# One tile in sixteen of a graph layer's gather made by column sums on VectorE and ScalarE

## The chip, the cores and the metric

The program runs on one core of a Trainium2 chip. The metric is the device time of one execution in microseconds, the median of three runs. The engines are named as the profile names them: PE is TensorE (PEld its weight loads), DVE is VectorE, ACT is ScalarE, POOL is GpSimd, SP is SyncE; a q behind a name (SPq, DVEq) marks instructions of the engine's sequencer, which are not counted as busy.

## The reference, cut to what matters

```
# x (12500, 64), src and dst (200000,), edge_attr_41 (200000, 41); dst is sorted
total_edge = concatenate([x[src], x[dst], edge_attr_41], axis=-1)
f = sigmoid(bn(total_edge @ W1.T + b1, g1, bt1))     # bn: over all 200000 edges
h = f * softplus(bn(f, g2, bt2))
agg = segment_sum(h, dst, num_segments=12500)
y = layernorm(x + x + bn(agg, g3, bt3))              # bn over the nodes, layernorm over 64
```

## The kernel before, in words

The kernel has four stages, and the change is in the first. That stage computes z = total_edge @ W1.T + b1 for all edges, stores it, and collects its mean and variance. Before its loop it projects all nodes twice on PE: q_table holds x times the dst part of W1 (plus b1), p_table holds x times the src part.

The 200,000 edges are cut into 195 groups of 2 x 512 edges and one ragged group. A group's z is a 128x512 tile: rows 0 to 63 are the 64 features of its first 512 edges, rows 64 to 127 those of the other 512. Four sets of buffers serve the groups in turn (slot s is the group's number modulo 4; four groups are a turn).

For one group the engines do this. SP (`load`, L313) waits for z of four groups before, stores that group's `near_one` tile, spreads the dst numbers of the group two places back over 84 partitions (`spread_dst`, L306), and loads the edge features and twice 84 rows of q_table, whose first row it reads from SBUF into a register (L330). VectorE (`group`, L580) compares the spread dst with node numbers to make a 0/1 tile (`into_z`, L584), then waits for z of this group, copies the eight columns of src indices of the group four places ahead (`indices`, L516), takes statistics of z (L601) and makes `near_one` for stage three (L576). POOL (`gather`, L370) waits for those indices and for z of four groups before, and starts eight indirect DMAs, each of which fetches 128 rows of p_table (4 tiles of 128 edges, 2 halves). PE (`group`, L426) multiplies the 0/1 tile and the edge features with q rows and weights (L423), waits for the gathered rows, and adds them by four 128x128 matmuls with the identity (L456). ScalarE copies z from PSUM and stores it (L494 to L497).

From group 160 on, `fetch_ahead` (L291) lets SP bring 20 chunks of finished z (768 KB each) back into SBUF, one with each group, for stage two: eight into the space of `agg`, twelve into `s_all`. Both spaces are otherwise free during the loop, but for small parts of `s_all`.

In stage three VectorE already reads numbers from SBUF into registers, six by one instruction (L934), and adds to places of `agg` that these registers name (L908).

Of the kernel before, what the change touches and what calls it, by code (L numbers as in the profile page):

```python
# [17 lines left out]
P = 128  # L18
# [17 lines left out]
BLOCKS = NODE_TILES // (2 * PAIRS)  # L36
PARTS_OF_BLOCK = [slice(0, 4), slice(4, PAIRS)]

E_ROWS = P - WIN
# [67 lines left out]

def build(nc, xt, x_nodes, src_t, src_r, dst_t, dst_r, dst_h, dst_hr, e_main, e_ragged,
          x, w_dst, w_src, w_edges, b1, g1, bt1, g2, bt2, g3, bt3, out):
    ctx = ExitStack()  # L110
    with ctx:
# [57 lines left out]
        with stage:  # L169
            def sb(name, shape, dt=F32):  # L170
                return stage.enter_context(nc.sbuf_tensor(name, shape, dt))

            S = 4
            src_idx = sb("src_idx", [P, GROUPS, 2 * TILES], I32)
# [56 lines left out]
            q_stored = sem("q_stored")  # L231
            projected, q_biased = sem("projected"), sem("q_biased")
            p_projected, p_copied, p_stored = sem("p_projected"), sem("p_copied"), sem("p_stored")
            dst_cast, lows, bases_out, bases_in, flag_set = (sem(n) for n in ("dst_cast", "lows", "bases_out", "bases_in", "flag_set"))
# [18 lines left out]
            summed_up = sem("summed_up")  # L253

            blk = stage.enter_context(nc.Block())

            @blk.sync
            def _(sp):
# [33 lines left out]
                def fetch_ahead(n):  # L292


                    c = C_SLOTS + n
                    for s in range(S):
                        sp.wait_ge(z_stored[s], 16 * (-(-((c + 1) * CHUNK - s) // S)))
                    sp.dma_start(early[n] if n < EARLY else s_in[n - EARLY], chunk_of(c)).then_inc(z_ahead, 16)

# [13 lines left out]

                def load(g, s, size, general):
                    if isinstance(g, int) and FETCH_AT <= g < FETCH_AT + EARLY + C_SLOTS:
                        fetch_ahead(g - FETCH_AT)
                    after(sp, z_ready, g - S + 1)
                    if not isinstance(g, int) or g >= S:
                        store_near(g - S, s)
                    if general:  # L320
                        spread_dst(g, s, size)
                    elif not isinstance(g, int) or g >= S:
                        spread_dst(g - D_LAG, (s - D_LAG) % S, FULL)
                    if size is FULL:
                        sp.dma_start(e_in[s], e_main[bass.ds(g, 1)].rearrange("a r h w -> (a r) h w")).then_inc(loaded[s], 16)
                    else:
                        sp.dma_start(e_in[s][:, :, 0:size.half], e_ragged).then_inc(loaded[s], 16)
                    if not general:
                        for h in range(2):
                            base = sp.value_load(base_s[:, bass.ds(g * 2 + h, 1)], min_val=0, max_val=N_PAD - WIN)  # L330
                            sp.dma_start(q_in[s][:, h, :], q_table[bass.ds(base, WIN), :]).then_inc(q_loaded[s], 16)
                    else:
                        with sp.Fori(0, WINDOWS) as w:
                            sp.wait_ge(win_used, g * WINDOWS + w + 1)
                            sp.dma_start(qw_in[:], q_table[bass.ds(w * WIN, WIN), :]).then_inc(win_loaded, 16)

                def all_groups(general):
                    if not general:
                        for g in range(S - D_LAG):
                            spread_dst(g, g, FULL)  # L340
                    for g in range(S):
                        load(g, g, FULL, general)
                    with sp.Fori(1, FETCH_AT // S) as i:
                        for s in range(S):
                            load(i * S + s, s, FULL, general)
                    for g in range(FETCH_AT, GROUPS):
# [22 lines left out]
            def _(gp):  # L369
                def gather(g, s, size, table):  # L370
# [20 lines left out]
                for g in range(S):  # L391
                    gather(g, g, FULL, x)
                gp.wait_ge(p_stored, 16 * BLOCKS)
                with gp.Fori(1, R_TURN) as i:
                    for s in range(S):
                        gather(i * S + s, s, FULL, p_table)
                for g in range(R_TURN * S, GROUPS):
                    gather(g, g % S, FULL, p_table)
                gather(GROUPS, R_SLOT, RAGGED, p_table)

            @blk.tensor
            def _(pe):
# [22 lines left out]

                def group(g, s, turn, size, general):  # L426
                    w = size.half
# [6 lines left out]
                    else:  # L434
# [7 lines left out]
                    pe.wait_ge(gathered[s], turn * 2 * TILES * 16 + 2 * size.tiles * 16)  # L442

# [10 lines left out]
                    else:  # L454
                        for t in range(size.tiles):
                            mm = pe.matmul(z_ps[s % 2][:, t * size.tile:(t + 1) * size.tile], edges(t), eye, start=False, stop=(t == size.tiles - 1))  # L456
                    mm.then_inc(z_ready, 1)

                def all_groups(general):
                    rounds(pe, GROUPS, S, lambda g, s, turn: group(g, s, turn, FULL, general))  # L460
                    group(GROUPS, R_SLOT, R_TURN, RAGGED, general)
                    pair_sums(pe, fold, tmp, pair, aggr, paired)
# [10 lines left out]
            def _(act):  # L473
# [24 lines left out]

                def rows_and_z(g, s, turn, size):
                    if isinstance(g, int) and g < S:  # L500
                        copy_rows(g, s, size)
                    copy_z(g, s, turn, size)
                rounds(act, GROUPS, S, lambda g, s, turn: rows_and_z(g, s, turn, FULL))
                rows_and_z(GROUPS, R_SLOT, R_TURN, RAGGED)
                act.preload_act_table_set("sqrt_and_others")
# [7 lines left out]
            def _(v):  # L513
# [65 lines left out]

                def group(g, s, turn, size, general, more):  # L580
                    v.wait_ge(d_loaded[s % 2], 16 * (2 * turn + s // 2 + 1))
# [5 lines left out]
                    else:  # L587
# [7 lines left out]
                        v.wait_ge(win_hot, g * WINDOWS + WINDOWS)  # L595
                        v.sem_inc(hot_ready, 1)
                    if more:
                        v.wait_ge(z_ready, g + 1)
                        indices(g + S, s)
# [3 lines left out]
                def all_groups(general):  # L603
                    for g in range(S):
                        group(g, g, 0, FULL, general, True)
                        near_of(g, g, 0)
                    with v.Fori(1, GROUPS // S - 1) as i:
                        for s in range(S):
                            group(i * S + s, s, i, FULL, general, True)
                            near_of(i * S + s, s, i)  # L610

# [635 lines left out]
```

## Time and profile before

| | |
|---|---|
| runs | 2882.35, 2884.71, 2880.54 us, median 2882.35 |
| the profiled execution | 2878.08 us, span of its instructions 2876.3 us |
| stage one | 0 to 2347 us; its loop over groups from 85 to 2343 us |
| busy in the span | POOL 1743.0 us (61%), PE 1096.6 (38%), DVE 957.9 (33%), ACT 581.8 (20%) |
| POOL's gathers from p_table | 1532, 943 ns each on average |
| DMA | 393.95 MB, mean 137 GB/s |

A row of the groups of instructions gives line, engine, operation, the tiles it writes and reads, its shapes and count; then the time busy in us and the mean of one in ns; then the idle time of the engine just before these instructions and what ended most of it. A row of the order of time gives start and duration in us, engine, line, operation and tiles; in brackets the idle time before it. The ends of matmuls are modelled. "remote" and "issue" mean that the profile names no instruction that ended a wait.

### The profile page before, as it was taken

How to read it: one execution, taken by the hardware profiler on the slowest of the kernel's cores; microseconds unless marked ns; L12 is line 12 of the kernel's file. 1: busy time of each engine (PE TensorE's matmuls, PEld its weight loads, DVE VectorE, ACT ScalarE, POOL GpSimd, SP SyncE). 2: the span in 40 equal slices, each digit the busy share in tenths (PEclk: the TensorE clock that was granted, in tenths of full speed). 3: DMA queues.
4: the chain of work that ended last, by engine and by line, in shares of the span. 5: the costliest groups of instructions: out<-in, count | busy, mean ns of one | idle time of the engine just before them, and what ended most of it. 6: DMA issues, size and time to landing. Idle time of an engine off the chain costs nothing. (4 is left out here: it accounts for less than half of the span.)

```text
span 2876.3 us, 27646 instructions
## 1 busy us (share of the span) xinstructions
PE 1096.6 (38%) x6592; PEld 666.0 (23%) x6592; DVE 957.9 (33%) x1765; ACT 581.8 (20%) x547; POOL 1743.0 (61%) x1678
## 2 busy tenths in 40 slices
PE   3333333332333333333333333333333320387777
PEld 3111111111111111111111111111111110366663
DVE  2122212121222122221221222221222249799895
ACT  1000000000000000000000000000000038799984
POOL 4566666666666666666666666666666630476764
PEclk8555655555565555556555555555565555699998
DMA  6343433343443334433433333346553429688742
GB/s 200 110 117 99 119 103 106 96 120 95 113 113 104 112 101 115 110 114 98 111 109 109 106 108 108 106 138 183 172 160 110 111 77 381 222 274 263 259 138 90
DMA packets 256468, 393.95 MB, mean 137 GB/s; under 512 B 80304, under 2 KB 132982, under 8 KB 256118
## 3 DMA queue, kind: packets, MB, share of 16 engines
q1 hardware_dynamic: 176114, 284.24, 30.7%
q0 software_dynamic: 50048, 51.30, 9.9%
q10 hardware_dynamic: 30240, 57.64, 5.4%
q8 instruction: 28, 0.46, 0.1%
q14 instruction: 38, 0.31, 0.0%
HBM read 297.82 MB, written 95.17 MB: 137 GB/s over the span
## 5 line engine op out<-in xcount | busy, mean ns | idle before, releaser
L377 POOL DMA_INDIRECT rows<-p_table,idx x1532 | 1445.0, 943 | 828.9 <-issue 505.6
L423 PE MATMUL z_ps<-into_z,with_w 128*64 128x512 f32 (+1 forms) x784 | 381.3, 1072 | 1497.0 <-issue 1056.9
L516 DVE COPY idx<-src_idx 128x8 int32 (+1 forms) x195 | 34.0, 176 | 1636.3 <-remote 1186.8
L494 ACT ACTIVATE z_sb<-z_ps 128x512 f32<-128x512 f32 x196 | 116.7, 596 | 2115.3 <-remote 1458.5
L423 PEld LDWEIGHTS z_ps<-into_z,with_w 128*64 128x64 f32 x784 | 56.7, 200 | 1553.5 <-issue 1116.1
L456 PEld LDWEIGHTS z_ps<-ident,rows 128*128 128x128 f32 x1532 | 334.8, 323 | 304.7 <-issue 304.7
L456 PE MATMUL z_ps<-ident,rows 128*128 128x128 f32 x1532 | 386.0, 431 | 0.0
L845 POOL TENSOR_TENSOR h_buf<-h_buf,s_all 128x1536 f32<-128x1536 f32 x66 | 223.4, 3432 | 91.8 <-ACT h_buf L819 91.8
L584 DVE TENSOR_TENSOR into_z<-d_in,node_ps 84x1024 f32<-84x1024 f32 x196 | 236.0, 1204 | 32.8 <-DMA d_in<-dst_f 31.5
L601 DVE BATCH_NORM_STATS2 stats<-z_sb 128x512 f32 (+1 forms) x196 | 135.7, 693 | 132.4 <-issue 67.0
L856 PE MATMUL sum_ps<-near,h_rows 128*64 128x84 f32 x3128 | 152.3, 244 | 50.4 <-DVE agg L908 42.0
L856 PEld LDWEIGHTS sum_ps<-near,h_rows 128*64 128x64 f32 x3128 | 128.3, 139 | 76.2 <-issue 68.8
L916 DVE COPY h_rows<-turn_ps 128x512 f32<-128x512 f32 x196 | 129.7, 687 | 14.4 <-PE turn_ps L866 10.4
L866 PE MATMUL turn_ps<-ident,h_buf 128*128 128x128 f32 (+1 forms) x782 | 108.2, 292 | 26.1 <-POOL h_buf L845 26.0
L831 ACT ACTIVATE h_buf<-s_all,bn 128x1536 f32<-128x1536 f32 x66 | 108.1, 1639 | 0.1
L715 DVE BATCH_NORM_STATS2 stats<-s_all 128x6 f32<-128x512 f32 (+1 forms) x171 | 102.0, 676 | 0.5 <-ACT s_all L690 0.3
L866 PEld LDWEIGHTS turn_ps<-ident,h_buf 128*128 128x128 f32 (+1 forms) x782 | 91.4, 149 | 33.4 <-POOL h_buf L845 13.2
L908 DVE TENSOR_TENSOR agg<-agg,sum_ps 64x84 f32 x392 | 93.5, 238 | 15.2 <-PE sum_ps L856 7.5
L819 ACT ACTIVATE h_buf<-h_buf 128x1536 f32<-128x1536 f32 x66 | 96.9, 1468 | 2.1
L576 DVE TENSOR_TENSOR near_one<-q_ps,rel 128x336 f32<-128x336 f32 x195 | 95.7, 491 | 0.0
L690 ACT ACTIVATE s_all<-s_all,bn 128x1536 f32<-128x1536 f32 x57 | 92.2, 1663 | 11.8 <-DMA s_all<-edge_mem 11.8
L812 ACT ACTIVATE s_all<-s_all,bn 128x1536 f32<-128x1536 f32 (+1 forms) x54 | 84.1, 1636 | 0.1
(129 smaller groups left out, 493.9 us busy)
## 6 DMA issues: line engine op xcount, KB each, us to landing
s_all<-edge_mem SPq DMA_DIRECT2D x110, 768.0 KB, 6.7
d_in<-dst_f SPq DMA_DIRECT2D x195, 336.0 KB
edge_mem<-z_sb ACTq DMA_DIRECT2D x195, 256.0 KB
into_z<-e_main SPq DMA_DIRECT2D x195, 176.0 KB
near_mem<-near_one SPq DMA_DIRECT2D x195, 168.0 KB
near<-near_mem SPq DMA_DIRECT2D x65, 504.0 KB, 4.5
rows<-p_table,idx POOLq DMA_INDIRECT x1532
with_w<-q_table SPq DMA_DIRECT2D x392, 21.0 KB
```

Of the source, the lines that this page charges most:

```text
L377: gp.indirect_dma_start(out=rows[s][0:size.tile, t, h, :], out_offset=None, in_=table, in_offset=bass.IndirectOffsetOnAxis(ap=idx[s][0:siz ...
L423: mm = pe.matmul(z_ps[s % 2][h * F:(h + 1) * F, 0:w], which(h)[0:height], into_z[s][0:height, h, 0:w], start=first, stop=False)
L456: mm = pe.matmul(z_ps[s % 2][:, t * size.tile:(t + 1) * size.tile], edges(t), eye, start=False, stop=(t == size.tiles - 1))
L494: act.activation(z_sb[s][:, 0:size.half], z_ps[s % 2][:, 0:size.half], ACT.Copy).then_inc(z_copied, 1)
L584: v.tensor_tensor(hot[s][:, :, 0:size.half], d_in[s % 2][:, :, 0:size.half], node_col[0:WIN, bass.ds(g * 2, 2)].rearrange("p (h a) -> p h ...
L601: v.bn_stats(stats[:, bass.ds(g, 1), :].rearrange("p a k -> p (a k)"), z_sb[s][:, 0:size.half]).then_inc(z_counted, 1)
L715: ins = v.bn_stats(stats[:, bass.ds(c * CHUNK + k, 1), :].rearrange("p a k -> p (a k)"), s_in[s][:, k, :])
L831: act.activation(m.cols(h_buf[m.slot % H]), m.cols(s_in[m.slot]), ACT.Exp, scale=bn2[:, 0:1], bias=bn2[:, 1:2]).then_inc(raised, 1)
L845: gp.tensor_tensor(m.cols(h_buf[m.slot % H]), m.cols(h_buf[m.slot % H]), m.cols(s_in[m.slot]), ALU.mult).then_inc(h_ready, 1)
L856: mm = pe.matmul(sum_ps[k][h * F:(h + 1) * F, 0:WIN], h_rows[m.slot % 2][0:n.tile, k, t, h * F:(h + 1) * F], hots[0:n.tile, h * n.tiles + ...
L866: mm = pe.transpose(turn_of(m, k)[0:m.size.tile, t, :], h_buf[m.slot % H][:, k, t * m.size.tile:(t + 1) * m.size.tile], ident[:])
L916: v.tensor_copy(h_rows[m.slot % 2][:, k][at], turn_of(m, k)[at]).then_inc(rows_ready, 1)
```

## The change

In turns 3 to 42 (`HAND`), the last tile of slot 3's group, 128 edges of each half, is no longer gathered. Instead a 128x128 tile `xh` of transposed node features is made column by column: column j is the sum of a column of `low_table` (x transposed in rows 0 to 63, zeros below) and one of `high_table` (zeros, and x transposed in rows 64 to 127), at the two source nodes' numbers. PE then multiplies `xh` with `w_rows`, the src weights for both halves, in place of the fourth identity matmul.

The 128 columns are spread over the four groups of a turn, 32 to a group: 20 by VectorE additions, 12 by ScalarE activations with the other column as bias. The numbers come from a list of 64 per group, which SP loads into `hand_idx`; VectorE reads it into registers in two lists of 20, ScalarE in one of 24. In a group VectorE makes its columns behind the compare and ahead of the wait for z, ScalarE ahead of its copy of z; in the diff the first `gather_by_hand` is ScalarE's, the second VectorE's. Each of these lists begins at a multiple of 16 bytes.

The two tables (each 128x12544) are loaded by 32 transfers in groups 4 to 11, into the spaces of `s_all` and `agg`. For this the fetches of finished chunks begin at group 175 instead of 160, after the last column is made. The loops of all engines are split into three: turns before, with, and after the columns; PE, POOL and VectorE count the gathers of slot 3 accordingly.

```diff
+SLOTS = 4
+BY_DVE, BY_ACT = 20, 12
+HAND = range(3, 43)
+PIECES = 16
...
+            low_table = s_all[:].rearrange("p s k w -> p (s k w)")[:, 0:N_PAD]
+            high_table = agg
+            hand_idx = [sb(f"hand_idx{s}", [1, 2 * P // S], I32) for s in range(S)]
+            xh = sb("xh", [P, P])
...
-            FETCH_AT = GROUPS // S * S - 32
+            FETCH_AT = HAND.stop * S + D_LAG + 1
...
+                def tiles_by_dma(self, s, size=FULL):
+                    return size.tiles - (1 if self.by_hand and s == S - 1 else 0)
...
+            def all_turns(eng, body, stop=R_TURN):
+                for s in range(S):
+                    body(s, s, 0, EARLIER)
+                for turns in (EARLIER, WITH_HAND, LATER):
+                    if turns.by_hand:
+                        eng.wait_ge(tables_in, 2 * PIECES * 16)
+                    with eng.Fori(max(turns.first, 1), min(turns.stop, stop)) as i:
+                        for s in range(S):
+                            body(i * S + s, s, i, turns)
...
+                def load_tables(n):
+                    if n == 0:
+                        sp.wait_ge(p_stored, 16 * BLOCKS)
+                        sp.wait_ge(places_made, 2)
+                    w = N_PAD // PIECES
+                    for table, x_t in ((low_table, x_low), (high_table, x_high)):
+                        sp.dma_start(table[:, n * w:(n + 1) * w], x_t[:, n * w:(n + 1) * w]).then_inc(tables_in, 16)
+                def load_hand(s, turn):
+                    part = WITH_HAND.part(s, turn)
+                    sp.wait_ge(by_dve, part)
+                    sp.wait_ge(by_act, part)
+                    sp.dma_start(hand_idx[s][:], hand_src[bass.ds(turn, 1), s]).then_inc(hand_loaded[s], 16)
...
+                    if isinstance(g, int) and S <= g < S + PIECES // 2:
+                        load_tables(2 * (g - S))
+                        load_tables(2 * (g - S) + 1)
...
+                    if hand_turn is not None:
+                        load_hand(s, hand_turn)
...
-                    for t in range(size.tiles):
+                    for t in range(tiles):
                         for h in range(2):
                             j = h * size.tiles + t
                             gp.indirect_dma_start(out=rows[s][0:size.tile, t, h, :], out_offset=None, in_=table,
...
+                        by_dma = turns.tiles_by_dma(s, size)
+                        for t in range(by_dma):
                             mm = pe.matmul(z_ps[s % 2][:, t * size.tile:(t + 1) * size.tile], edges(t), eye, start=False, stop=(t == size.tiles - 1))
+                        if by_dma < size.tiles:
+                            pe.wait_ge(by_dve, turns.part(s, turn) + S)
+                            pe.wait_ge(by_act, turns.part(s, turn) + S)
+                            mm = pe.matmul(z_ps[s % 2][:, by_dma * P:], w_rows[:], xh[:], start=False, stop=True)
...
+                def gather_by_hand(s, turn):
+                    act.wait_ge(hand_loaded[s], 16 * (turn - HAND.start + 1))
+                    act.sem_inc(bumps, 1)
+                    _, places = nc.values_load_multi_w_load_instructions(
+                        hand_idx[s][:, 2 * BY_DVE:], engines=[mybir.EngineType.Activation], min_val=0, max_val=N_NODES - 1,
...
+                    for j in range(BY_ACT):
+                        col = s * P // S + BY_DVE + j
+                        ins = act.activation(xh[:, col:col + 1], low_table[:, bass.ds(places[2 * j], 1)], ACT.Identity,
+                                             bias=high_table[:, bass.ds(places[2 * j + 1], 1)])
+                    ins.then_inc(by_act, 1)
...
+                def gather_by_hand(s, turn):
+                    v.wait_ge(hand_loaded[s], 16 * (turn - HAND.start + 1))
+                    v.sem_inc(bumps, 1)
+                    for first in range(0, BY_DVE, BY_DVE // 2):
+                        _, places = nc.values_load_multi_w_load_instructions(
+                            hand_idx[s][:, 2 * first:2 * first + BY_DVE], engines=[mybir.EngineType.DVE], min_val=0, max_val=N_NODES - 1,
...
+                        for j in range(BY_DVE // 2):
+                            col = s * P // S + first + j
+                            ins = v.tensor_tensor(xh[:, col:col + 1], low_table[:, bass.ds(places[2 * j], 1)],
+                                                  high_table[:, bass.ds(places[2 * j + 1], 1)], ALU.add)
+                    ins.then_inc(by_dve, 1)
```

## Rows read from the trace of the kernel before

**Rows 1.** The page: busy time of the engines, and one row of its DMA issues.
```profile
PE 1096.6 (38%) x6592; PEld 666.0 (23%) x6592; DVE 957.9 (33%) x1765; ACT 581.8 (20%) x547; POOL 1743.0 (61%) x1678
...
s_all<-edge_mem SPq DMA_DIRECT2D x110, 768.0 KB, 6.7
```

**Rows 2.** Groups of instructions of POOL, 217 to 2094 us.
```profile
L377 POOL DMA_INDIRECT rows<-p_table,idx x1285 | 1212.2, 943 | 666.5 <-issue 427.1 <-DVE idx L516 239.4
```

**Rows 3.** A window: length; PE, PEld, DVE, ACT, POOL busy; clock, DMA share, GB/s.
```profile
217.00:2094.00 1877.00, 623.32 (x1920) 325.43 (x1920) 385.94 (x640) 95.42 (x161) 1210.77 (x1285) 0.57 0.41 114
```

**Rows 4.** Waits, 217 to 2094 us: us in total, times, longest.
```profile
DVE idx L516 <- remote: 1034.8, 90, 19.7
...
DVE idx L516 <- issue: 268.6, 53, 12.2
...
DVE idx L516 <- PE z_ps L456: 72.6, 17, 5.6
...
DVE into_z L584 <- DMA d_in<-dst_f: 27.0, 18, 2.7
```

**Rows 5.** Order of time, 1010 to 1048 us.
```profile
1014.28 2.08 PE L456 MATMUL z_ps<-ident,rows 128*128 128x128 f32 x8
...
1019.94 0.94 POOL L377 DMA_INDIRECT rows<-p_table,idx  x1 [0.31 <-issue]
...
1024.28 0.17 DVE L516 COPY idx<-src_idx 128x8 int32 x1 [11.96 <-remote]
...
1029.23 2.08 PE L456 MATMUL z_ps<-ident,rows 128*128 128x128 f32 x8
...
1031.47 0.17 DVE L516 COPY idx<-src_idx 128x8 int32 x1 [4.20 <-PE z_ps L456]
...
1036.63 2.08 PE L456 MATMUL z_ps<-ident,rows 128*128 128x128 f32 x8
...
1044.05 0.94 POOL L377 DMA_INDIRECT rows<-p_table,idx  x1 [0.30 <-issue]
...
1045.93 0.17 DVE L516 COPY idx<-src_idx 128x8 int32 x1 [11.26 <-issue]
```

**Rows 6.** Order of time, 2315 to 2344 us.
```profile
2320.81 0.90 POOL L377 DMA_INDIRECT rows<-p_table,idx  x1 [0.30 <-issue]
...
2325.42 0.60 ACT L494 ACTIVATE z_sb<-z_ps 128x512 f32<-128x512 f32 x1 [10.69 <-remote]
...
2332.44 0.60 ACT L494 ACTIVATE z_sb<-z_ps 128x512 f32<-128x512 f32 x1 [6.42 <-PE z_ps L456]
```

**Rows 7.** Views by line, L934 and L908: count, ns min/median/max, first and last start.
```profile
L934 DVEq TENSOR_LOAD <-base_c x66: 530/808/840, 2491.7 to 2808.5; - x66
...
L908 DVEq FUSED_REGOPS  x392: 53/55/71, 2497.2 to 2810.3; - x196
```

**Rows 8.** Order of time, 6 to 19 us: VectorE and POOL.
```profile
6.10 0.39 DVE L516 COPY idx<-src_idx 128x8 int32<-128x8 int32 x4 [6.10 <-DMA src_idx<-src_t]
...
9.93 1.68 POOL L377 DMA_INDIRECT rows<-x,idx  x1 [0.30 <-issue]
...
10.00 1.49 DVE L523 CAST s_all<-s_all 78x2560 f32<-78x2560 int32 x1 [3.51 <-DMA dst_ri<-dst_hr]
...
18.16 0.94 POOL L377 DMA_INDIRECT rows<-x,idx  x1 [0.30 <-issue]
...
18.16 0.18 DVE L535 TENSOR_TENSOR low_r<-low_r 2x1 f32<-2x1 f32 x1
```

**Rows 9.** Windows before and with the fetch of chunks.
```profile
1490.00:1958.00 468.00, 155.34 (x480) 80.95 (x480) 96.67 (x161) 23.98 (x41) 301.87 (x320) 0.57 0.42 116
1958.00:2192.00 234.00, 78.32 (x240) 40.75 (x240) 48.18 (x81) 12.25 (x21) 150.96 (x160) 0.56 0.55 162
```

**Rows 10.** Groups of instructions by form, of 128x1.
```profile
L1183 DVE TENSOR_TENSOR tmp<-tmp 128x1 f32<-128x1 f32 x3 | 0.5, 158 | 0.1
...
L1114 ACT ACTIVATE tmp<-tmp 128x1 f32<-128x1 f32 x1 | 0.2, 203 | 0.7 <-DVEq L1189 0.7
```

More of the change, by code:

```diff
@@ L253, in build, with __init__, gathered, part @@
             summed_up = sem("summed_up")
+            class Turns:
+                def __init__(self, first, stop, by_hand, before):
+                    self.first, self.stop, self.by_hand, self.before = first, stop, by_hand, before
+                def tiles_by_dma(self, s, size=FULL):
+                    return size.tiles - (1 if self.by_hand and s == S - 1 else 0)
+                def gathered(self, s, turn, size=FULL):
+                    done = self.before[s] + (turn - self.first) * 2 * self.tiles_by_dma(s)
+                    return 16 * (done + 2 * self.tiles_by_dma(s, size))
+                def part(self, s, turn):
+                    return (turn - self.first) * S + s + 1
+            def following(first, stop, by_hand, turns=None):
+                before = [0] * S
+                if turns:
+                    before = [turns.before[s] + (turns.stop - turns.first) * 2 * turns.tiles_by_dma(s) for s in range(S)]
+                return Turns(first, stop, by_hand, before)
+            EARLIER = following(0, HAND.start, False)
+            WITH_HAND = following(HAND.start, HAND.stop, True, EARLIER)
+            LATER = following(HAND.stop, R_TURN, False, WITH_HAND)
+            HAND_DONE = (len(HAND) + 1) * S
+            def all_turns(eng, body, stop=R_TURN):
[7 more added lines that the diff above has]
+                            body(i * S + s, s, i, turns)
             blk = stage.enter_context(nc.Block())
@@ L340, in all_groups @@
                             spread_dst(g, g, FULL)
[L341 to L343 removed]
+                    for g in range(HAND.start * S):
+                        load(g, g % S, FULL, general)
+                    with sp.Fori(HAND.start, HAND.stop) as i:
                         for s in range(S):
[L345 to L346 removed]
+                            load(i * S + s, s, FULL, general, i)
+                    for g in range(HAND.stop * S, GROUPS):
                         load(g, g % S, FULL, general)
@@ L369, in _, with gather @@
             def _(gp):
-                def gather(g, s, size, table):
+                def gather(g, s, size, table, tiles):
                     gp.wait_ge(idx_ready, g + 1)
@@ L391, in _ @@
                 for g in range(S):
-                    gather(g, g, FULL, x)
+                    gather(g, g, FULL, x, TILES)
                 gp.wait_ge(p_stored, 16 * BLOCKS)
-                with gp.Fori(1, R_TURN) as i:
-                    for s in range(S):
-                        gather(i * S + s, s, FULL, p_table)
+                for turns in (EARLIER, WITH_HAND, LATER):
+                    with gp.Fori(max(turns.first, 1), turns.stop) as i:
+                        for s in range(S):
+                            gather(i * S + s, s, FULL, p_table, turns.tiles_by_dma(s))
                 for g in range(R_TURN * S, GROUPS):
-                    gather(g, g % S, FULL, p_table)
-                gather(GROUPS, R_SLOT, RAGGED, p_table)
+                    gather(g, g % S, FULL, p_table, TILES)
+                gather(GROUPS, R_SLOT, RAGGED, p_table, T_TILES)
             @blk.tensor
@@ L424, in window, with group @@
                     return mm
-                def group(g, s, turn, size, general):
+                def group(g, s, turn, turns, size, general):
                     w = size.half
@@ L441, in group @@
                             window(s, w, lambda h: with_w_all, WIN, False).then_inc(win_used, 1)
-                    pe.wait_ge(gathered[s], turn * 2 * TILES * 16 + 2 * size.tiles * 16)
+                    pe.wait_ge(gathered[s], turns.gathered(s, turn, size))
                     def edges(t):
@@ L603, in all_groups, with full @@
                 def all_groups(general):
[L604 to L610, printed above, removed]
+                    def full(g, s, turn, turns):
+                        group(g, s, turn, FULL, general, True, turn if turns.by_hand else None)
+                        near_of(g, s, turn)
+                    v.sem_inc(by_dve, S)
+                    all_turns(v, full, GROUPS // S - 1)
                     v.wait_ge(z_counted, COUNTED)
```

41 lines of the change are left out of this document (30 added, 11 removed).

## The prediction

> **What bounds the kernel now.** I read the page's table of engines first, then the groups of instructions, the windows and the waits of the stretch that the change touches, and last the order of time inside two of its groups. No engine is full: the busiest is POOL with 61% of the span [rows 1]. The edited loop runs from turn 3 to turn 42, which is 160 groups; the stretch from 217 to 2094 us holds them, 1877 us or 11.73 us a group [rows 3]. In it POOL starts eight gathers a group. One takes 0.943 us and the next follows 0.30 us later, so a group costs POOL 10.0 us [rows 2, 5]. The other 1.7 us are pauses: POOL waits for the indices that VectorE copies once z of four groups before is done, 239.4 us by name and a part of the 427.1 that have none [rows 2].
>
> The waits say that this is not a plain queue behind POOL. VectorE's copy of the indices waits for z in every group. 70 of these waits (53 and 17) last 4.9 us on average; 90 last 11.5 us, and their end is put down to nothing that the profile shows [rows 4]. The order of time shows both kinds [rows 5]. TensorE's matmuls of one group are recorded as over at 1016.36 us, but z is seen by VectorE only at 1024.28, after POOL's last gather of its list ended at 1020.88. The next z is seen at 1031.47, 0.16 us after its matmuls. The one after it is recorded as over at 1038.71 and seen at 1045.93, again after POOL's list ended (1044.99). Once POOL has issued its last gather, at 2320.81, one late z comes at 2325.42, and the next follows it after 7.0 us [rows 6]. So a z is held back while POOL issues and let go near the end of a list of eight, and a group without such a hold takes 7.2 us (1024.28 to 1031.47). Why it is held, these rows don't say. I read the stretch as bound by POOL's lists: the end of a list lets z go, z lets the next list start.
>
> **The change part by part.**
>
> *Fewer gathers.* In each of 40 turns one list has six gathers instead of eight: 80 gathers at 0.943 + 0.30 us, 99.8 us less on POOL [rows 2, 5]. By the reading above this lies on the path. Bounds: 0 if lists don't set the pace; 117 us if each gather also takes its share of the pauses with it (11.73 us by 8, times 80) [rows 3].
>
> *Columns on VectorE.* Each group adds two loads of 20 indices into registers and 20 additions of 128x1. A load of registers takes 0.530 us at the shortest (the list of two of the last chunk) and 0.808 for six, so 0.07 us a value, and 20 values 1.79 us [rows 7]. An addition of 128x1 takes 0.158 us alone [rows 10]; four small copies in a row end within 0.39 us, 0.073 us for each one more [rows 8]; an operand whose place is in a register needs an instruction of 0.055 us on the sequencer [rows 7], and here there are two. A column is thus between 0.073 us and 0.158 + 0.11 = 0.27 us; I take 0.2, as two addresses and the push of the addition itself don't overlap on one sequencer. Two loads and 20 columns: 3.58 + 4.0 = 7.6 us a group (5.0 to 9.0). VectorE is busy 2.41 us a group now [rows 3], so its group becomes 10.0 us (7.5 to 11.4), below 11.73.
>
> The columns stand between the compare for a group and the wait for its z. In a held group they lie inside the 11.5 us wait and cost nothing. In the 70 others the cover is some 4.9 us; if the first load runs beside the compare, 7.6 - 1.8 - 4.9 = 0.9 us are too late, and 2.7 us if it doesn't. Behind them on VectorE wait the copy of the indices (POOL has a whole list to issue before it needs them, so nothing), the statistics and the next compare, and with that the next z. The next z is mostly a held one, whose matmuls are over 4.5 to 6.3 us before the list ends (1016.36 against 1020.88; 1038.71 against 1044.99) [rows 5]; a list of six takes 2.5 us off that, and 2 to 3.8 us of cover remain. Uncovered, it would be 70 x 0.9 to 2.7 = 63 to 190 us; I charge 25.
>
> *Columns on ScalarE.* 24 values in one load (0.53 + 22 x 0.07 = 2.1 us by VectorE's rate) and 12 activations at 0.203 us [rows 10]: 4.5 us, where ScalarE is busy 0.6 us a group [rows 3]. The shortest group of 7.2 us hides it. 0; without cover at most 160 x 0.5.
>
> *The fourth slot.* Its z waits for both engines' columns, then for one more 128x128 matmul pair; three tiles' matmuls remain of four, so TensorE's work is the same (2.08 us for eight [rows 5]). In a group without hold z comes 1 to 3 us later; 40 groups, 70 in 160 of them not held: 17 to 50 us, less the same cover. I charge 10, between 0 and 50.
>
> *Tables.* 32 transfers of 401 KB, 12.8 MB, go through SP's queue ahead of the loads of groups 4 to 11, 1.6 MB a group. The kernel before does something like it: 20 chunks of 768 KB in groups 160 to 179, and there 20 groups take 234 us, 11.7 us each, as the 40 before them do (468 us), while the DMA rate goes from 116 to 162 GB/s [rows 9]. Twice the rate has no row; 0 to 8 x 5 us (a transfer of 768 KB lands in 6.7 us [rows 1]); I take 5. These fetches move to groups 175 to 194 and cost nothing where they were; the last is issued some 30 us before the stage ends: 0, up to 10.
>
> *SP's queue.* Each group adds two waits and one transfer of 256 bytes, behind the spread of dst and ahead of the edge features and two rows of q. The waits are over by then: the same slot's z, and VectorE's work behind the columns, were waited for just before. The next spread comes later, and the compare already waits 27.0 us in all for it [rows 4]. Half as much again to double: 10 to 30 us, I take 15.
>
> Sum: -100 + 25 + 0 + 10 + 5 + 15 = -45 us. The profiled execution took 2878.08 us, its span 2876.3; the median of the three runs is 2882.35. 2882.35 - 45 = 2837 us.
>
> *A rule against the change.* A short addition of VectorE with two SBUF operands begins with a gather at 18.16 us; it takes 0.18 us, and the gather keeps its 0.94; the long cast at 10.00 us does stretch a gather from 0.94 to 1.68 [rows 8]. The Trainium skill (SBUF — State Buffer, section "SBUF: two separate sides") has an exclusive lock there: VectorE with two SBUF inputs and GpSimd share a port pair, and who comes second blocks for the other's whole instruction. The long cast agrees, the short addition doesn't show it; it has two lanes, and it is only one. By the rule VectorE's columns would run only between gathers, as in the second rival.
>
> **The rivals.**
>
> 1. *z is held for a time of its own, not until the list ends (slower).* For it: the two holds shown last 7.9 and 7.2 us after the matmuls, though their lists ended 4.5 and 6.3 us after them [rows 5], and after the very last gather z still took 3.7 us [rows 6]. Against: the held z follow a list's end, and holds vanish with POOL's gathers. Then six gathers in place of eight give nothing back (0), and what VectorE does too late is no longer covered: 70 x 0.9 to 2.7 us (middle 126), the fourth slot 30, SP 15, tables 5: +176 us, 3058; with half of it covered 2970. It decides from the point where VectorE's columns end later than z would: 4.9 us after the compare.
>
> 2. *VectorE's columns become the bound (slower).* From 11.73 - 2.41 = 9.3 us of columns a group on, each further us costs 160 us. If columns fit only into the 0.30 us between gathers, one to two in 1.25 us, 20 take 12.5 to 25 us: +1000 us and more. If a column merely takes 0.4 us (waits for POOL now and then), 3.6 + 8 + 2.41 = 14.0 us a group, +2.3 x 160 = +365 us, 3247. For it: the stretched gather and cast [rows 8]. Against: the unstretched addition there.
>
> 3. *Gain and cost meet.* 25 us become 80 and the rest stays: about +10 to -5 us, 2877 to 2892.
>
> **How the numbers follow.** I give the forecast 0.50, the first rival 0.27, the second 0.13, the third 0.10. Within 0.2% (5.8 us, what the runs of this kernel can tell apart) is 0.08 of it, most of the third. Faster: 0.50 and a little of the third, 0.51; slower: 0.27 + 0.13 + 0.01 = 0.41. The forecast's own range: from 2882 - 117 + 5 = 2770 to 2872, where the terms of 25, 10 and 15 become 1.7 times as large. The whole range goes up to 3050 to take in most of the first rival and leaves out the second: 2770 to 3050.
>
> **What would show it.** In the profile after: 1484 gathers instead of 1564, still 0.94 us each and 0.30 apart; VectorE some 3 us busier a group, with 3200 additions of 128x1; the groups of the stretch at about 11.4 us. Right on POOL: z still seen after the end of a list, and the list of six followed by an earlier z. The first rival: POOL's pauses grow by 2.5 us a turn or more and groups become longer than 11.73 us. The second: the index copy no longer waits for z at all, and VectorE's columns fill its group; gathers above 0.95 us or columns above 0.2 us would show the shared port. The prediction is wrong if the stretch becomes longer than 1877 us.

## The result, and the profile after

The changed kernel takes 3043.56 us (median of 8 runs, 3036.3 to 3045.76), where the kernel before took 2884.33 (median of 8 runs). The ratio to the kernel before is 1.0549, interval 1.0538 to 1.0561: slower by 158 us, where 45 us faster was forecast. The profiled execution took 3037.78 us. The page's engines, and three of its groups of instructions (busy us, mean ns of one; idle time ahead of them and what ended it; L590 is ScalarE's columns, L690 VectorE's):

```profile
PE 1121.5 (37%) x6592; PEld 676.9 (22%) x6592; DVE 1428.1 (47%) x4965; ACT 975.6 (32%) x2467; POOL 1667.7 (55%) x1598
...
L451 POOL DMA_INDIRECT rows<-p_table,idx x1452 | 1369.6, 943 | 1069.7 <-DVE idx L616 636.4 <-issue 426.6 <-DVE idx L737 6.6
...
L690 DVE TENSOR_TENSOR xh<-s_all,agg 128x1 f32 x3200 | 465.5, 161 | 1005.6 <-issue 999.7
L590 ACT ACTIVATE xh<-s_all,agg 128x1 f32 x1920 | 394.1, 282 | 636.1 <-issue 635.9
```

The gathers are what was said: 1452 here and 32 of x, at 943 ns. So are the additions themselves, 161 ns. Ahead of them stand 1000 us that nothing in the profile accounts for. The same 160 groups as in [rows 3] now fill 226 to 2257 us; the window (length, then PE, PEld, DVE, ACT, POOL busy, clock, DMA share, GB/s):

```profile
226.00:2257.00 2031.00, 640.76 (x1920) 329.47 (x1920) 852.74 (x3820) 486.19 (x2068) 1133.92 (x1202) 0.55 0.36 99
```

2031 us against 1877 [rows 3], 12.69 us a group against 11.73: 154 us, all but a few of the loss. Groups of instructions in that window, POOL's and VectorE's copy of the indices (columns as above):

```profile
L451 POOL DMA_INDIRECT rows<-p_table,idx x1202 | 1133.9, 943 | 897.3 <-DVE idx L616 552.1 <-issue 345.3
```
```profile
L616 DVE COPY idx<-src_idx 128x8 int32 x160 | 31.9, 199 | 65.3 <-issue 27.8 <-PE z_ps L536 15.2 <-remote 13.9
```

POOL's busy time fell by 77 us and its idle time rose by 231 [rows 2, 3]. The rise is in waits for VectorE's copy of the indices, 552.1 against 239.4. And that copy, which waited 1376 us for z before [rows 4], waits 65: VectorE arrives last now. The order of time shows how (start, us, engine, line; in brackets the idle time before it):

```profile
1001.99 0.16 DVE L690 TENSOR_TENSOR xh<-s_all,agg 128x1 f32 x1 [1.24 <-issue]
...
1002.70 0.16 DVE L690 TENSOR_TENSOR xh<-s_all,agg 128x1 f32 x1 [0.56 <-issue]
...
1004.10 0.16 DVE L690 TENSOR_TENSOR xh<-s_all,agg 128x1 f32 x1 [1.24 <-issue]
...
1007.24 0.94 POOL L451 DMA_INDIRECT rows<-p_table,idx  x1 [0.30 <-issue]
...
1008.30 0.16 DVE L690 TENSOR_TENSOR xh<-s_all,agg 128x1 f32 x1 [1.24 <-issue]
1009.70 0.16 DVE L690 TENSOR_TENSOR xh<-s_all,agg 128x1 f32 x1 [1.24 <-issue]
1011.09 0.30 DVE L690 TENSOR_TENSOR xh<-s_all,agg 128x1 f32 x2 [1.23 <-issue]
1011.38 0.60 ACT L576 ACTIVATE z_sb<-z_ps 128x512 f32<-128x512 f32 x1 [11.20 <-remote]
...
1012.76 1.43 DVE L690 TENSOR_TENSOR xh<-s_all,agg 128x1 f32 x10 [1.37 <-issue]
1014.25 0.17 DVE L616 COPY idx<-src_idx 128x8 int32 x1
...
1015.28 0.94 POOL L451 DMA_INDIRECT rows<-p_table,idx  x1 [7.11 <-DVE idx L616]
```

While POOL gathers, columns start 0.70 or 1.40 us apart. Its last gather starts at 1007.24; 4 us later the slow steps end, and ten columns take 1.43 us. Only then comes the copy of the indices, for which POOL has waited 7.11 us. Of these, 3.2 us pass before z itself is there: POOL's list ended at 1008.18, and ScalarE's copy of this z starts at 1011.38. A z that comes some 3 us after the list is nothing new (1020.88 to 1024.28 in [rows 5]); the 2.9 us from there to the copy of the indices are new. The load and the address instruction of the columns are on VectorE's sequencer (count; ns min/median/max):

```profile
L685 DVEq TENSOR_LOAD <-hand_idx x320: 5/1349/2496, 213.5 to 2236.5; - x160
```
```profile
L690 DVEq FUSED_REGOPS  x3200: 4/69/1393, 214.9 to 2239.1; - x189
```

The slow steps were there before: SP's instructions in the kernel before, which no row of the prediction looked at, have a median of 0.15 us and reach 1.40 us. In the stretch of [rows 3], 537 of SP's 2155 register instructions (FUSED_REGOPS and MOVE, counted in the trace) take over 0.5 us. The row of L330:

```profile
L330 SPq FUSED_REGOPS  x704: 2/152/1400, 74.9 to 2325.3; - x176
```

### The profile page after: what moved, and what is told of

Same layout as the page of the kernel before. It is cut to its first block and busy times, and to the rows that moved or that the text cites. A ratio compares the mean times of both kernels' runs of the same rounds, so it can differ in the third digit from the quotient of the medians.

```text
span 3035.9 us, 39709 instructions
## 1 busy us (share of the span) xinstructions
PE 1121.5 (37%) x6592; PEld 676.9 (22%) x6592; DVE 1428.1 (47%) x4965; ACT 975.6 (32%) x2467; POOL 1667.7 (55%) x1598
## 3 DMA queue, kind: packets, MB, share of 16 engines
q0 software_dynamic: 47488, 48.67, 8.8%
## 5 line engine op out<-in xcount | busy, mean ns | idle before, releaser
L451 POOL DMA_INDIRECT rows<-p_table,idx x1452 | 1369.6, 943 | 1069.7 <-DVE idx L616 636.4
L690 DVE TENSOR_TENSOR xh<-s_all,agg 128x1 f32 x3200 | 465.5, 161 | 1005.6 <-issue 999.7
L590 ACT ACTIVATE xh<-s_all,agg 128x1 f32 x1920 | 394.1, 282 | 636.1 <-issue 635.9
L532 PEld LDWEIGHTS z_ps<-ident,rows 128*128 128x128 f32 (+1 forms) x1452 | 320.2, 324 | 306.5 <-issue 306.5
L532 PE MATMUL z_ps<-ident,rows 128*128 128x128 f32 (+1 forms) x1452 | 372.9, 435 | 0.0
L934 ACT ACTIVATE h_buf<-h_buf 128x1536 f32<-128x1536 f32 x66 | 96.9, 1468 | 2.1
```

Source lines behind the costliest of these rows:

```text
L451: gp.indirect_dma_start(out=rows[s][0:size.tile, t, h, :], out_offset=None, in_=table, in_offset=bass.IndirectOffsetOnAxis(ap=idx[s][0:siz ...
L590: ins = act.activation(xh[:, col:col + 1], low_table[:, bass.ds(places[2 * j], 1)], ACT.Identity, bias=high_table[:, bass.ds(places[2 * j ...
L690: ins = v.tensor_tensor(xh[:, col:col + 1], low_table[:, bass.ds(places[2 * j], 1)], high_table[:, bass.ds(places[2 * j + 1], 1)], ALU.add)
```

## The experiments

Ratios are to the kernel before on the same chip; 1% is 29 us. Each edit is to the changed kernel unless said otherwise, and is cut to its main lines.

**e1: no columns.**
```diff
   v.wait_ge(hand_loaded[s], 16 * (turn - HAND.start + 1))
-  _, places = nc.values_load_multi_w_load_instructions(...)
-  ins = v.tensor_tensor(xh[:, col:col + 1], ...)
-  ins.then_inc(by_dve, 1)
+  v.sem_inc(by_dve, 1)                    # ScalarE alike
-  mm = pe.matmul(z_ps[s % 2][:, by_dma * P:], w_rows[:], xh[:], start=False, stop=True)
+  mm = pe.matmul(z_ps[s % 2][:, by_dma * P:], w_rows[:], ident[:], start=False, stop=True)
```


> Left out: all 32 columns of every group and the loads of their places; TensorE multiplies the identity in place of the assembled tile. The six gathers of every fourth list, the tables, the moved fetches and SP's extra transfer stay. Theory A (while POOL issues gathers, each instruction on VectorE's and ScalarE's sequencers takes 0.70 us, so the columns overrun the group and POOL waits for its indices): with the columns gone nothing overruns, the fewer gathers come through, 80 x 1.24 us less than before: about 2785 to 2840 us. Theory B (VectorE's additions with two SBUF operands and POOL share a port): the same time. Theory C (z is held for a time of its own, so that six gathers give nothing back): 2880 to 2910 us.

Measured: 2798.66 us, 0.9716 (0.9693 to 0.9739). All of the loss is in making the columns, and six gathers do give time back; theory C, the first rival, falls.

**e2: fixed places.**
```diff
-  low_table[:, bass.ds(places[2 * j], 1)], high_table[:, bass.ds(places[2 * j + 1], 1)]
+  low_table[:, 2 * col:2 * col + 1], high_table[:, 2 * col + 1:2 * col + 2]
```


> The places are still loaded into registers, but every column is taken from a fixed place of the two tables: the same 3200 additions and 1920 activations with the same operands in SBUF, without the instructions that work out an address from a register. Theory A: a column costs at most one slow step of 0.70 us in place of two, and none if only the address instructions are slow; VectorE no longer overruns by much: 2790 to 2930 us, additions that follow each other 0.7 us or less apart while POOL issues. Theory B: the two SBUF operands are the same, so 3030 to 3050 us.

Measured: 2827.8 us, 0.9817 (0.9799 to 0.9835). The unused loads are not in this kernel either, as the trace shows. B falls: same operands, same gathers beside them, and only 1.0% above e1. The additions, and three of them in order of time while POOL gathers:

```profile
L690 DVE TENSOR_TENSOR xh<-s_all,agg 128x1 f32<-128x1 f32 x3200 | 289.0, 151 | 489.7 <-issue 488.9
```
```profile
1006.56 0.16 DVE L690 TENSOR_TENSOR xh<-s_all,agg 128x1 f32<-128x1 f32 x1 [1.25 <-issue]
...
1007.95 0.16 DVE L690 TENSOR_TENSOR xh<-s_all,agg 128x1 f32<-128x1 f32 x1 [1.23 <-issue]
1008.67 0.16 DVE L690 TENSOR_TENSOR xh<-s_all,agg 128x1 f32<-128x1 f32 x1 [0.56 <-issue]
```

Slow steps remain (489 us in all), 0.72 or 1.39 us from one column to the next, though each is a single instruction. So A's arithmetic, 0.70 us an instruction and two of them a column, is not what happens.

**e3: tables only.**
```diff
-  WITH_HAND = following(HAND.start, HAND.stop, True, EARLIER)
+  WITH_HAND = following(HAND.start, HAND.stop, False, EARLIER)   # no lists, no columns
```


> Eight gathers in every list and no columns, as in the kernel before; only the tables are loaded (12.8 MB in groups 4 to 11) and the 20 fetches are moved to groups 175 to 194. Theories A, B and C: 2884 to 2900 us. A fourth theory (the tables or the moved fetches cost most of the 159 us): 2980 us or more.

Measured: 2884.71 us, 1.0010 (0.9995 to 1.0025), as expected.

**e4: no gathers in the 160 groups.**
```diff
-  gather(i * S + s, s, FULL, p_table, turns.tiles_by_dma(s))
+  gather(i * S + s, s, FULL, p_table, 0 if turns.by_hand else TILES)
```


> Left out: all gathers of the 160 groups with columns (TensorE uses the rows left in the buffers); columns, loads and all else stay. Theory A: without gathers no slow steps; columns 0.14 us apart throughout, a group of 7.5 to 9.5 us, 2200 to 2540 us in all. Theory D (the long loop bodies starve the sequencers of instructions, whatever POOL does): columns 1.4 us apart in part as now, groups of 11 us or more, over 2750 us.

Measured: 2203.95 us, one run. The window of the 160 groups, and the columns:

```profile
207.40:1413.30 1205.90, 641.91 (x1920) 330.54 (x1920) 837.14 (x3821) 465.89 (x2067) 25.47 (x27) 0.57 0.41 134
```
```profile
L693 DVE TENSOR_TENSOR xh<-s_all,agg 128x1 f32 x3200 | 457.5, 159 | 280.5 <-issue 262.2
```

7.54 us a group, with all columns and loads in it. The idle time ahead of columns is 262 us where it was 1000: 737 us, 4.6 a group, are there only while POOL gathers. D, a cause in the loops themselves, falls.

**e7: plain transfers in place of the gathers.**
```diff
-  gp.indirect_dma_start(out=rows[s][...], in_=table, in_offset=...(ap=idx[s][...]))
+  gp.dma_start(rows[s][0:size.tile, t, h, :], table[P * (4 * s + t):P * (4 * s + t) + P, :])
```


> In the 160 groups POOL starts plain transfers in place of the gathers: as many, of the same 128 rows of 256 bytes into the same places, but of consecutive rows of p_table, without a list of indices. Columns, loads and all else stay. Theory A3 (the slow steps come of what POOL does to start an indirect transfer): no slow steps, groups of 7.5 to 9 us, 2200 to 2500 us. Theory A4 (they come of the many small packets of any such transfer): slow steps as now, 2900 to 3050 us.

Measured: 2204.98 us, one run. POOL's transfers and the columns:

```profile
L452 POOL DMA_DIRECT2D rows<-p_table x1200 | 634.6, 537 | 557.5 <-DVE idx L619 536.1 <-issue 21.4
...
L693 DVE TENSOR_TENSOR xh<-s_all,agg 128x1 f32 x3200 | 457.2, 159 | 287.2 <-issue 276.3
```

As many rows of the same size through the same queue (47488 packets and 48.67 MB in either kernel), and hardly a slow step: of SP's 2595 register instructions in the 160 groups 10 take over 0.5 us, in e4 8. So it is the indirect transfers that bring them, not the number or the size of the packets. The rows here are consecutive and a gather's are scattered, so e7 doesn't tell the start of an indirect transfer from the places that it reads.

**e5: loads kept, places fixed** but for the last column of each load.
```diff
+  at = [bass.ds(places[2 * j + k], 1) if j == BY_DVE // 2 - 1 else slice(2 * col + k, 2 * col + k + 1) for k in range(2)]
```


> As with fixed places, but the loads of the registers stay: only the last column of each load takes its two places from registers, all others are fixed. The kernel with fixed places had neither loads nor address instructions and took 2828 us. Theory A1 (of the 216 us between it and the changed kernel the address instructions are the larger part, each 0.70 us while POOL issues): 2840 to 2920 us. Theory A2 (the loads are the larger part: two of 1.35 us in every group, ahead of columns that would otherwise be over before the slow steps begin): 2940 to 3030 us.

Measured: 2835.84 us, 0.9847 (0.9830 to 0.9863). The loads alone (the trace has all 320 of VectorE's) add 0.3% to e2; A2 falls. What the changed kernel has beyond this one is an address instruction for nearly every column: 1.0549 against 0.9847, 202 us.

**e6: addresses kept, no loads.**
```diff
+  load_once()   # eight registers, ahead of the loop
-  bass.ds(places[2 * j], 1)
+  bass.ds(places_v[2 * j % 8], 1)
```


> Eight registers are loaded once, ahead of the loop; every column still takes both its places from registers, with its address instructions, but no group loads anything. Theory A1: 2920 to 3020 us. Theory A2: 2840 to 2920 us.

Measured: 2828.04 us, 0.9806 (0.9776 to 0.9835). It doesn't test what it was meant to: the trace has 160 address instructions in place of 3200, they were worked out ahead of the columns. It shows that an operand whose place is in a register costs no more than a fixed one.

**e9: another instruction for the address instruction.** To e5:
```diff
+  v.sem_inc(bumps, 1)       # ahead of each column; ScalarE alike
   ins = v.tensor_tensor(...)
```


> Fixed places with the loads kept (2836 us), and ahead of every column one increment of a semaphore that nothing waits for, in the place of the address instruction of the changed kernel: as many instructions on the sequencers as there, none of them an address. Theory A4 (while POOL issues gathers any instruction on a sequencer takes 0.70 us, whatever it does): 2980 to 3045 us. Theory A5 (only the working out of an address from a register is slow): 2835 to 2870 us.

Measured: 3085.2 us, 1.0604 (1.0584 to 1.0625), on a chip where the kernel before took 2908. The loss is back in full with increments that nobody waits for, and a little more than A4 allowed; A5 falls. An address instruction costs what it does as one more instruction on the sequencer: of the two kinds tried, an address and an increment, neither is cheaper.

**e14 and e15: one engine's columns alone.**
```diff
-  (VectorE's columns and loads)      # e14; ScalarE's in e15
+  v.sem_inc(by_dve, 1)
```


> VectorE's 20 columns and their loads are left out, ScalarE makes its 12 (TensorE multiplies the identity in place of the tile). Theory A: ScalarE, with one load and 0.6 us of other work in a group, hides nearly all of its columns: 2800 to 2830 us. Rival (ScalarE's columns, ahead of its copy of z, cost as much per column as VectorE's): 2870 to 2900 us.

Measured: 2856.59 us, 0.9848 (0.9830 to 0.9866): 1.3%, 38 us, above e1, between the two theories.

> ScalarE's 12 columns and their load are left out, VectorE makes its 20. Theory A: nearly all of the loss stays, 2980 to 3040 us. Rival: 2920 to 2960 us.

Measured: 3020.53 us, 1.0411 (1.0391 to 1.0431): 7.0%, 200 us, above e1. The two add up: 38 + 200 and e1's 0.9716 make 1.0543, the changed kernel's 1.0549.

**e8: 12 columns on VectorE, 20 on ScalarE.**
```diff
-BY_DVE, BY_ACT = 20, 12
+BY_DVE, BY_ACT = 12, 20
```


> 12 columns on VectorE and 20 on ScalarE in place of 20 and 12. Theory A: VectorE's columns set the pace and each takes 1.4 us while POOL issues, so 40% fewer of them give back about that share of the 245 us between the changed kernel and the one without columns: 2930 to 2980 us. Rival (ScalarE's columns, ahead of its copy of z, set the pace): 3050 us or more.

Measured: 2909.17 us, 1.0100 (1.0084 to 1.0117): faster than expected. 40% fewer columns on VectorE give back 54% of the 240 us.

**Where VectorE's cover ends.** The copy of the indices in the same 160 groups, in e1, e2, e5 and e9 (e8 has 581.8, e15 60.3):

```profile
L608 DVE COPY idx<-src_idx 128x8 int32 x160 | 28.6, 179 | 1126.7 <-remote 747.7 <-issue 239.3 <-PE z_ps L532 97.0
```
```profile
L616 DVE COPY idx<-src_idx 128x8 int32 x161 | 28.4, 176 | 386.0 <-issue 118.5 <-PE z_ps L532 106.5 <-remote 101.4
```
```profile
L617 DVE COPY idx<-src_idx 128x8 int32 x161 | 27.9, 174 | 218.3 <-PE z_ps L532 63.0 <-remote 60.1 <-PE z_ps L536 57.0
```
```profile
L618 DVE COPY idx<-src_idx 128x8 int32 x160 | 30.8, 192 | 49.2 <-issue 23.1 <-PE z_ps L536 15.8 <-PE z_ps L532 2.4
```

From e1 to e2 the columns use 741 us of this wait and cost 29 us. From e5 on there are 218 us left; 153 more go in the changed kernel, and that costs 202 us. VectorE's waiting covers its columns until it is used up. That is why loads and address instructions don't add up. It is not the whole account: e8 has 581.8 us of it left, more than e2, and is 82 us slower than e2, with 20 columns on ScalarE.

**e12 and e13: POOL copies its own indices**, in the changed kernel and in the kernel before.
```diff
   after(gp, z_ready, g - S + 1)
+  gp.tensor_copy(idx[s][:], src_idx[:, bass.ds(g, 1), :]...).then_inc(idx_ready, 1)
+  gp.wait_ge(idx_ready, g + 1)
-  v.wait_ge(z_ready, g + 1); indices(g + S, s)
```


> The changed kernel, computing all of it, but POOL copies its indices itself, right after it has seen z, and VectorE copies none. Theory A6 (what VectorE's columns cost comes of POOL's waits, 636 us by name, for the copy of the indices that queues behind them): the waits go, 2800 to 2900 us. Theory A7 (the columns hold up VectorE's next compare, and with it z): POOL then waits for z instead, 2980 to 3080 us.

Measured: 2874.03 us, 0.9906 (0.9877 to 0.9934), with the same columns.

> The kernel before with the same edit alone: POOL copies its indices. Both theories: the copy followed z by 0.2 us there and now costs POOL 0.2 to 0.3 us a group itself: 2870 to 2950 us.

Measured: 2885.55 us, 0.9938 (0.9918 to 0.9958). POOL's rows in e12:

```profile
L455 POOL DMA_INDIRECT rows<-p_table,idx x1452 | 1376.5, 948 | 538.6 <-issue 435.7 <-POOL idx L447 100.5 <-PE z_ps L538 0.9
...
L447 POOL COPY idx<-src_idx 128x8 int32 (+1 forms) x195 | 38.1, 195 | 329.9 <-remote 149.2 <-PE z_ps L538 95.0 <-PE z_ps L542 46.0
```
VectorE's columns in e12, 226 to 2100 us:
```profile
L688 DVE TENSOR_TENSOR xh<-s_all,agg 128x1 f32 x3181 | 459.9, 162 | 631.0 <-issue 630.2
```

The waits of 636 us for VectorE are gone; POOL idles 869 us in these two rows, not 1070. A6 holds: of the 6.4 points that e12 takes off the changed kernel, 0.6 are what the edit is worth without columns. A7 explains at most what is left, 1.9% above e1. The edit does more than shorten the queue, though: ahead of VectorE's columns in the 160 groups there are 631 us of idle time, where the changed kernel has 997.6, so part of what e12 gives back is fewer slow steps. Why they are fewer, no run shows.

**e10 and e11: the compare a group ahead**, with the columns and without them.
```diff
-  compare(g); columns; wait z(g); copy indices; statistics; near
+  compare(g + 1); wait z(g); copy indices; statistics; near; columns    # e11: no columns, eight gathers
```


> The changed kernel, computing all of it, with VectorE's work in another order: the compare of the next group comes ahead of the wait for this group's z, and the columns come behind the statistics and the compare for the aggregation, not between the compare and the wait. Theory A6 (the columns cost what they do because the copy of the indices and the next compare queue behind them): the columns now have a group of slack, 2800 to 2880 us. Theory A7 (VectorE's occupation by loads, address instructions and columns is itself longer than a group): the order does not matter, 2990 to 3050 us.

Measured: 3184.33 us, 1.0944 (1.0904 to 1.0984).

> The same order of VectorE's work, but with eight gathers in every list and no columns (the tables are still loaded): what the order is worth by itself. All theories: 2850 to 2890 us, since VectorE had 11.5 us of waiting in a held group and its compare was not late.

Measured: 3148.42 us, 1.0827 (1.0798 to 1.0857). The order is bad by itself, so e10 says nothing of A6 and A7. In e11 the early compare waits for its spread of dst, and the copy of the indices queues behind it:

```profile
DVE into_z L697 <- DMA d_in<-dst_f: 1753.6, 149, 23.9
```

**e16 and e17: POOL's copies with 12 or 16 columns on VectorE.**
```diff
-BY_DVE, BY_ACT = 20, 12
+BY_DVE, BY_ACT = 12, 20      # e17: 16, 16; both with the edit of e12
```


> The whole computation: POOL copies its indices, and VectorE makes 12 columns, ScalarE 20. Theory A8 (what is left of the loss, some 55 us over the kernel without columns, is VectorE's compare that its columns hold up): 2815 to 2860 us. Theory A9 (it is ScalarE's copy of z behind its columns): 2890 to 2930 us.

Measured: 2901.84 us, 0.9988 (0.9966 to 1.0010).

> The same with 16 columns on each. Theory A8: 2830 to 2865 us, less than with 20 on VectorE and more than with 12. Theory A9: 2875 to 2900 us, between those two the other way round.

Measured: 2870.49 us, 0.9879 (0.9857 to 0.9902). Neither theory alone: 20, 16 and 12 columns on VectorE give 0.9906, 0.9879 and 0.9988. Up to 16 on ScalarE nothing is lost; at 20 more is lost there than VectorE gains. VectorE's waits for ScalarE's copy of z fit that (e12, e17, e16: us in total, times, longest), though no run tests it alone:

```profile
DVE stats L712 <- ACT z_sb L582: 271.9, 91, 17.6
```
```profile
DVE stats L713 <- ACT z_sb L582: 379.1, 121, 16.8
```
```profile
DVE stats L713 <- ACT z_sb L582: 758.0, 117, 16.8
```

e17 makes all the columns and is faster than both kernels; against e13, which has none (on another chip), it gains 0.6%.

## Why the prediction was wrong

**Fewer gathers, -100, with SP's queue, +15.** Right in sum: e1 against e3 is 0.9716 against 1.0010, -85 us.

**Tables and the moved fetches, +5.** Right: e3, +3 us (-1 to +7).

**Columns on VectorE, +25.** This is the step that failed: measured +200. By the prediction's own sign of being wrong, a stretch longer than 1877 us, it fails (2031). Two things in the step were wrong.

The first is the duration. 7.6 us a group came from rows of stretches in which POOL gathers nothing, or in which nothing like the columns runs [rows 7, 8, 10]. There the sum of the parts holds: the trace after has ten columns in 1.43 us and a load of 1.35 us, 5.6 us a group, within the bounds of 5.0 to 9.0 (one address instruction a column, not two, and a shorter load than 1.79 us). While POOL gathers, steps of 0.70 or 1.40 us come in between, 4.6 us a group more (e4). The row that tells it was in the trace of before, SP's instructions of up to 1.40 us; the rows of small instructions were read where the engine was quiet, not beside what it would run beside.

The second is the cover. "POOL has a whole list to issue before it needs them, so nothing" charged the late copy of the indices with 0. It carries most of the loss. In POOL's 81 pauses of over 1.5 us (549 us in all; 85 and 292 us before), worked out from the order of time, the copy of the indices begins 209 us in all after ScalarE's copy of the same z, where it was 1 us before; z itself comes 75 us later in all. With that copy on POOL (e12) the same columns leave 0.9906. The list was no cover because the slow steps last as long as the list does and some microseconds more. VectorE makes its columns in earnest when POOL has stopped, and POOL starts again when they are done: 2.9 of the 7.11 us of pause in the order of time above. POOL's waits for the copy come to 552 us, of which 239 were there before.

**Columns on ScalarE, 0 (at most 80).** Measured 38 us, within the bound. Ahead of its columns stand 636 us of the same idle time, and its copy of z stands behind them.

**The fourth slot, +10.** Not measured by itself; e2, which has this wait and the columns without address instructions, is 29 us above e1. In the changed kernel's 160 groups TensorE waits 96.8 us for VectorE's columns, in 18 of 40 turns; how much of that lies on the path is not shown.

**The sum.** Without the columns' terms the prediction has -100 + 5 + 15 = -80 us; e1 measured -2.84%, -82 us. The rest is 35 forecast and 240 measured. That 3044 us lies inside the whole range is no merit: the range was drawn up to 3050 for the first rival.

**The rivals.** The first, z held for a time of its own, is refuted by e1, and by e4, where without gathers no group is held (7.54 us each). That its 3058 us and its signs (longer pauses of POOL, longer groups) came out is luck: it lets the six gathers give back nothing, where they gave 85 us (e1 against e3), and charges VectorE's columns 126, where they cost 200. The third came nowhere near. The second had the right sign to look for, the copy of the indices that no longer waits for z, and one of its prices, a column of 0.4 us that "waits for POOL now and then", is nearest to what happened: 14.0 us a group there, 12.7 here. Its mechanism was the wrong one. The additions take 161 ns and the gathers 943, where the kernel before has 158 and 943 [rows 2, 10], and e2 has both operands in SBUF and took 2828 us where a shared port would have left 3030 at the least. SP, which adds nothing, has the slow steps too. The Trainium skill (SBUF — State Buffer, section "SBUF: two separate sides") has VectorE with two SBUF inputs and GpSimd lock each other out of their port pair, if GpSimd's instruction reads SBUF; the prediction left that condition out, and its long cast, with a single input, is not such a case. With these short additions beside gathers, which read their indices from SBUF, no run here shows the lock.

**What brings the slow steps.** Shown: POOL's indirect transfers (e4, e7). They hit address instructions, increments (e9) and the columns themselves (e2) on VectorE, and instructions of ScalarE and SP as well (the rows of L690 and L590 after, and of L330 before). The Trainium skill (Perfetto Trace Analysis, section "Sequencer Loop") has each sequencer read the next instruction and push it into its engine's queue or, if it is a control instruction, start to carry it out. That agrees with e9, where an increment of a semaphore delays the column behind it as an address does. Not shown: whether it is the start of an indirect transfer or its reading of scattered rows (in the trace after, counted from POOL's last start in a run of gathers, the last packet ends after 2.1 us and VectorE's last address instruction of over 0.5 us after 3.1, in the median, so the steps go on past the starts), why that slows the sequencers of other engines, why the slow steps begin only some microseconds into a run of gathers, and why a step is 0.70 us at one time and 1.40 at another.

## What to carry to other kernels

Take the price of a small instruction from a stretch in which the other engines do what they will do beside it: here a column and its address take 0.14 us with POOL quiet, and 0.70 or 1.40 in long stretches beside its gathers. Before work is put into an engine's wait, look who waits for the next instruction behind it, and put that instruction on the engine that needs it: moving one copy of indices to POOL turned 5.5% slower into 0.9% faster, 0.6% of which it gives without columns too. A wait covers work until it is used up and not a little beyond: of VectorE's wait here, the first 741 us cost 29 us, the last 153 cost 202.

## What the runs showed of the hardware

Some microseconds after POOL begins to start indirect transfers, instructions on the sequencers of VectorE, ScalarE and SP come in steps of 0.70 or 1.40 us, until some 4 us after its last start (in the order of time above from 1007.24 to 1011.09; 3.8 us at most for VectorE's address instructions in the trace after). Without such transfers (e4), or with plain ones of consecutive rows (e7), VectorE's 3200 columns have 262 to 276 us of idle time ahead of them and not 1000, and a group takes 7.5 to 7.6 us and not 12.7. So groups held for a late z, as in the kernel before [rows 4, 5], go away with the indirect transfers too.

A plain transfer of 128 rows of 256 bytes costs POOL 0.54 us, a gather of as many 0.94 (e7). Operands with their places in registers, 160 address instructions in place of 3200, cost no more than fixed ones (e6, 2828.04 us, against e2, 2827.8).
